# A transformer layer on eight cores: projections spread evenly between attention steps, the softmax product on VectorE, and value and sum matmuls in tiles of 64 columns

## The diff under test

Projections are handed out by a new plan. Values and sums become four matmuls per step, each into 64 partitions: two for the values of both heads in bank `pX[0]`, two for the sums in `pX[1]`. `vbuf` holds values alone. ScalarE takes Ln straight from the bank of sums, VectorE copies the bank of values and later multiplies.

```diff
 def fill_plan():
-    cost = []
+    cost, need = [], []
     for n, (gi, kt) in enumerate(STEPS):
         h = GROUPS[gi][1]
-        cost.append(0.1 + 0.9 * (512 - first_col(h, kt)) / 512 + (1.8 if n == LAST[gi] else 0.0))
-    until = FIRST[31] - 3
-    total = sum(cost[:until])
-    plan, pos, spent = [], 16, 0.0
+        cost.append(0.1 + 0.9 * (512 - first_col(h, kt)) / 512 + (1.2 if n == LAST[gi] else 0.0))
+        need.append(max([16] + [16 * (JOB_AT[("q",) + GROUPS[gj]] + 1) for gj in range(32) if FIRST[gj] <= n + 3]))
+    plan, pos, want = [], 16, 16.0
     for n, (gi, kt) in enumerate(STEPS):
-        spent += cost[n]
-        want = 16 + (16 * NQKV - 16) * min(1.0, spent / total)
-        for gj in range(32):
-            if FIRST[gj] <= n + 3:
-                want = max(want, 16 * (JOB_AT[("q",) + GROUPS[gj]] + 1))
-        ahead = min(gi + NQ - 1, 31)
-        want = min(want, 16 * (JOB_AT[("q",) + GROUPS[ahead]] + 1), 16 * NQKV)
-        if n >= FIRST[30] + 7:
-            want = max(pos, 16 * NQKV) + 4
-        want = max(pos, int(want))
-        plan.append([(x // 16, x % 16) for x in range(pos, want)])
-        pos = want
+        rate, ahead = 0.0, 0.0
+        for m in range(n, NS):
+            ahead += cost[m]
+            rate = max(rate, (need[m] - pos) / ahead)
+        want = max(want, pos) + rate * cost[n]
+        last = min(gi + NQ - 1, 31)
+        top = min(16 * (JOB_AT[("q",) + GROUPS[last]] + 1), 16 * NQKV)
+        if n >= FIRST[30] + 7 and need[n] == 16 * NQKV:
+            want, top = max(pos, 16 * NQKV) + 4, 16 * (NQKV + 16)
+        stop = max(pos, need[n], min(int(want + 0.5), top))
+        plan.append([(x // 16, x % 16) for x in range(pos, stop)])
+        pos = stop
...
         def values(n):
...
             if kt == 0 and gi >= 1:
-                t.wait_ge(ve_dr, 2 * gi)
+                t.wait_ge(ve_dr, gi)
+                t.wait_ge(sc_ln, gi)
...
             for a in range(2):
-                i = t.matmul(pX[a][:, c0:512], v4[:, kt, 2 * (p // 4) + a, :], e3[n % NE][:, a, c0:512],
+                t.matmul(pX[0][64 * a:64 * a + 64, c0:512], v4[:, kt, 2 * (p // 4) + a, :], e3[n % NE][:, a, c0:512],
+                         start=(kt == 0), stop=(kt == 4 * h + 3))
+            for a in range(2):
+                i = t.matmul(pX[1][64 * a:64 * a + 64, c0:512], ones128[:, 0:64], e3[n % NE][:, a, c0:512],
                              start=(kt == 0), stop=(kt == 4 * h + 3))
             i.then_inc(pe_pv, 1)
...
         def reciprocal(gi):
-            s.wait_ge(ve_dr, 2 * gi + 2)
+            s.wait_ge(pe_pv, LAST[gi] + 1)
             if gi >= 2:
-                s.wait_ge(gp_att, 2 * gi - 2)
+                s.wait_ge(ve_att, gi - 1)
             rec = rec_t[gi % 2]
-            s.activation(out=rec[0:64, :], in_=xa_t[gi % 2][64:128, :], func=AF.Ln).then_inc(sc_ln, 1)
-            s.activation(out=rec[64:128, :], in_=xb_t[gi % 2][0:64, :], func=AF.Ln).then_inc(sc_ln, 1)
-            s.wait_ge(sc_ln, 2 * gi + 2)
+            s.activation(out=rec[:, :], in_=pX[1], func=AF.Ln).then_inc(sc_ln, 1)
+            s.wait_ge(sc_ln, gi + 1)
             s.activation(out=rec[:, :], in_=rec[:, :], func=AF.Exp, scale=-1.0).then_inc(sc_rec, 1)
...
-                if LAST[gi] + 3 == n:
+                if LAST[gi] + 2 == n:
                     reciprocal(gi)
...
         def drain(gi):
             v.wait_ge(pe_pv, LAST[gi] + 1)
             if gi >= 2:
-                v.wait_ge(gp_att, 2 * gi - 2)
+                v.wait_ge(ve_att, gi - 1)
             v.tensor_copy(out=xa_t[gi % 2][:, :], in_=pX[0]).then_inc(ve_dr, 1)
-            v.tensor_copy(out=xb_t[gi % 2][:, :], in_=pX[1]).then_inc(ve_dr, 1)
+
+        def apply(gi):
+            p, h = GROUPS[gi]
+            v.wait_ge(sc_rec, gi + 1)
+            v.wait_ge(ve_dr, gi + 1)
+            v.tensor_tensor(out=at3[:, p, 512 * h:512 * h + 512], in0=xa_t[gi % 2][:, :],
+                            in1=rec_t[gi % 2][:, :], op=ALU.mult).then_inc(ve_att, 1)
...
+            for gi in range(32):
+                if LAST[gi] + 5 == n:
+                    apply(gi)
...
-        def apply(gi):
-            p, h = GROUPS[gi]
-            g.wait_ge(sc_rec, gi + 1)
-            for a, src in ((0, xa_t), (1, xb_t)):
-                rows = slice(64 * a, 64 * a + 64)
-                g.tensor_tensor(out=at3[rows, p, 512 * h:512 * h + 512], in0=src[gi % 2][rows, :],
-                                in1=rec_t[gi % 2][rows, :], op=ALU.mult).then_inc(gp_att, 1)
```

More of the change, by code:

```diff
@@ L242, in build_program @@
     kbuf = at("kbuf", 96 * KB, 4 * T, BF16)
-    vbuf = at("vbuf", 104 * KB, 64 * 128, BF16)
+    vbuf = at("vbuf", 104 * KB, 64 * 64, BF16)
     e_t = [at(f"e{k}", (120 + 2 * k if k < 4 else 182 + 2 * (k - 4)) * KB, 1024, BF16) for k in range(NE)]
@@ L249, in build_program @@
     xa_t = [at(f"xa{k}", (192 + 2 * k) * KB, 512, F32) for k in range(2)]
-    xb_t = [at(f"xb{k}", (196 + 2 * k) * KB, 512, F32) for k in range(2)]
     r_t = [at("r0", 128 * KB, 16 * 512, F32), at("r1", 96 * KB, 16 * 512, F32)]
@@ L329, in build_program @@
     ve_scl, ve_k, ve_f, ve_mask, ve_dr = sem("ve_scl"), sem("ve_k"), sem("ve_f"), sem("ve_mask"), sem("ve_dr")
+    ve_att = sem("ve_att")
     ve_mean1, ve_msq1, ve_var1 = sem("ve_mean1"), sem("ve_msq1"), sem("ve_var1")
@@ L334, in build_program @@
         sem("ve_y"))
-    gp_ones, gp_att, gp_rb, gp_sub = sem("gp_ones"), sem("gp_att"), sem("gp_rb"), sem("gp_sub")
+    gp_ones, gp_rb, gp_sub = sem("gp_ones"), sem("gp_rb"), sem("gp_sub")
     xb = xbuf.rearrange("p (t n) -> p t n", t=16)
@@ L341, in build_program @@
     v4 = vbuf.rearrange("p (t g n) -> p t g n", t=8, g=8)
-    vpair = vbuf.rearrange("p (t g n) -> p t g n", t=8, g=4)
+    v3 = vbuf.rearrange("p (t n) -> p t n", t=8)
     e3 = [e.rearrange("p (a n) -> p a n", a=2) for e in e_t]
@@ L386, in job @@
                     if m == 0:
-                        t.wait_ge(gp_att, 64 if h == 1 else 2 * (GROUP_AT[(15, 0)] + 1))
+                        t.wait_ge(ve_att, 32 if h == 1 else GROUP_AT[(15, 0)] + 1)
             if h == 1 and kind != "o" and k in (0, 8):
@@ L450, in tensor_program @@
             job(0, k)
-        t.wait_ge(sc_v, 8)
-        t.wait_ge(gp_ones, 4)
+        t.wait_ge(sc_v, 4)
+        t.wait_ge(gp_ones, 2)
         for n in range(NS + 2):
@@ L466, in sums1 @@
                 if h == 0:
-                    t.wait_ge(ve_dr, 64)
+                    t.wait_ge(ve_att, 32)
                 else:
@@ L622, in scalar_program @@
             s.wait_ge(pe_kv0, 4 + kt + 1)
-            src = bank[4 + kt].rearrange("p (g a d) -> p g a d", g=4, a=2)
-            s.copy(out=vpair[:, kt, :, 0:64], in_=src[:, :, 0, :]).then_inc(sc_v, 1)
-            s.copy(out=vpair[:, kt, :, 192:256], in_=src[:, :, 1, :]).then_inc(sc_v, 1)
+            s.copy(out=v3[:, kt, :], in_=bank[4 + kt]).then_inc(sc_v, 1)
         def reciprocal(gi):
-            s.wait_ge(ve_dr, 2 * gi + 2)
+            s.wait_ge(pe_pv, LAST[gi] + 1)
             if gi >= 2:
-                s.wait_ge(gp_att, 2 * gi - 2)
+                s.wait_ge(ve_att, gi - 1)
             rec = rec_t[gi % 2]
-            s.activation(out=rec[0:64, :], in_=xa_t[gi % 2][64:128, :], func=AF.Ln).then_inc(sc_ln, 1)
-            s.activation(out=rec[64:128, :], in_=xb_t[gi % 2][0:64, :], func=AF.Ln).then_inc(sc_ln, 1)
-            s.wait_ge(sc_ln, 2 * gi + 2)
+            s.activation(out=rec[:, :], in_=pX[1], func=AF.Ln).then_inc(sc_ln, 1)
+            s.wait_ge(sc_ln, gi + 1)
             s.activation(out=rec[:, :], in_=rec[:, :], func=AF.Exp, scale=-1.0).then_inc(sc_rec, 1)
@@ L652, in square1 @@
             if h == 0 and m == 0:
-                s.wait_ge(gp_att, 64)
+                s.wait_ge(ve_att, 32)
             if 16 * h + m >= 2:
@@ L752, in take @@
             elif kind == "v":
-                src = pF[j % 2].rearrange("p (g a d) -> p g a d", g=4, a=2)
-                v.tensor_copy(out=vpair[:, m, :, 0:64], in_=src[:, :, 0, :])
-                v.tensor_copy(out=vpair[:, m, :, 192:256], in_=src[:, :, 1, :]).then_inc(ve_f, 1)
+                v.tensor_copy(out=v3[:, m, :], in_=pF[j % 2]).then_inc(ve_f, 1)
             else:
@@ L770, in drain @@
             if gi >= 2:
-                v.wait_ge(gp_att, 2 * gi - 2)
+                v.wait_ge(ve_att, gi - 1)
             v.tensor_copy(out=xa_t[gi % 2][:, :], in_=pX[0]).then_inc(ve_dr, 1)
-            v.tensor_copy(out=xb_t[gi % 2][:, :], in_=pX[1]).then_inc(ve_dr, 1)
+        def apply(gi):
[4 more added lines that the diff above has]
+                            in1=rec_t[gi % 2][:, :], op=ALU.mult).then_inc(ve_att, 1)
         take(0)
-        for n in range(NS + 2):
+        for n in range(NS + 6):
             if n < NS:
@@ L780, in vector_program @@
                         take(j)
-            if n >= 2:
+            for gi in range(32):
+                if LAST[gi] + 5 == n:
+                    apply(gi)
+            if 2 <= n < NS + 2:
```

(12 more changed lines are left out.)

## What the kernel has to compute

```python
def _L0_attn_ref(hidden_states, cu_seqlens, Wq, Wk, Wv, Wo):      # 32 heads of 64, 8 KV heads
    q = (hidden_states @ Wq.T).reshape(B, Q, NUM_HEADS, HEAD_DIM)
    k = jnp.repeat((hidden_states @ Wk.T).reshape(B, Q, NUM_KV_HEADS, HEAD_DIM), rep, axis=2)
    v = jnp.repeat((hidden_states @ Wv.T).reshape(B, Q, NUM_KV_HEADS, HEAD_DIM), rep, axis=2)
    scores = jnp.einsum('bqhd,bkhd->bhqk', q, k) / np.sqrt(HEAD_DIM)
    scores = jnp.where(mask, scores, neg)                          # causal, in segments of 1024
    probs = jax.nn.softmax(scores, axis=-1)
    out = jnp.einsum('bhqk,bkhd->bqhd', probs, v).reshape(B, Q, -1)
    return out @ Wo.T

x = _layernorm(x + _L0_attn_ref(x, ...))
x = _layernorm(x + _L0_ffn_ref(x, ...))    # Hadamard transform, up and gate 2048 -> 8192, silu * up,
                                           # Hadamard transform, down 8192 -> 2048
```

## The kernel as it stood

| | before |
|---|---|
| median of 3 runs | 2124.72 us (2123.05 to 2459.84) |
| the profiled execution, its own time | 2125.42 us |
| its span, slowest core | 2123.8 us |
| TensorE busy | 1915.9 us, 90% |
| ScalarE, VectorE, GpSimd busy | 482.4, 405.8, 286.3 us |
| value matmuls (L426), 384 | 116.1 us busy, 75.6 us idle before them |
| score matmuls (L411), 384 | 79.1 us busy, 4.7 us idle before them |
| Q, K, V projection matmuls with `wq` (L398), 512 | 123.1 us busy |
| exponential (L644), 192 | 151.4 us busy |
| product on GpSimd (L923), first of two groups of 32 | 40.2 us busy, 1255 ns each |

### Its profile

The page is one execution under the profiler, slowest core; times in us unless marked ns, Lnnn a source line. Parts: engine busy times, 40 slices in busy tenths (PEclk is TensorE's granted clock), DMA queues, the critical chain, the costliest instruction groups (busy, mean ns, idle before and its releaser), DMA issues.

```text
span 2123.8 us, 23999 instructions; the slowest of 8 cores (2113.4 to 2123.8 us)
## 1 busy us (share of the span) xinstructions
PE 1915.9 (90%) x8640; PEld 813.0 (38%) x8640; DVE 405.8 (19%) x624; ACT 482.4 (23%) x707; POOL 286.3 (13%) x388
## 2 busy tenths in 40 slices
PE   6878877789586799999999999999998999999994
PEld 2322222234232344444444444444443444444441
DVE  0222222322525101010101101010105200000008
ACT  0355455551122211111111111111114100000000
POOL 3122222222514000000000000000000000000000
PEclk9988888889898899999999999999999999999997
DMA  9314442050636798878887888778893255554434
GB/s 150 57 29 62 68 67 40 11 154 5 99 70 98 107 112 95 93 94 88 98 90 93 91 97 92 88 96 94 93 100 40 48 87 90 90 84 77 81 64 159
DMA packets 82545, 177.98 MB, mean 84 GB/s; under 512 B 9568, under 2 KB 42464, under 8 KB 82432
## 3 DMA queue, kind: packets, MB, share of 16 engines
q0 software_dynamic: 40032, 130.29, 46.6%
q1 hardware_dynamic: 42400, 46.16, 13.2%
HBM read 273.01 MB, written 12.58 MB: 134 GB/s over the span
## 4 chain that ended last, share of the span: by engine, by line
PE 80%; DMA 5%; DVE 5%; issue 4%; ACT 2%; POOL 2%; DVEq 0%; ACTq 0%; SPq 0%; POOLq 0%
PE ps L535 20%; PE ps L549 20%; PE ps L611 19%; PE ps L398 11%; PE ps L426 4%; DMA zin<-zst 4%; PE ps L411 2%; DVE zmix L846 2%; DMA wkv<-wkv 2%; ACT e L644 1%; PE ps L519 1%; POOL r L954 1%; DVE e L765 1%; PE ps L565 1%; DVE yt L874 1%
## 5 line engine op out<-in xcount | busy, mean ns | idle before, releaser
L535 PE MATMUL ps<-xm,wslot 128*128 128x512 bf16 x2048 | 468.7, 382 | 1.2 <-DVE xm L817 1.2
L549 PE MATMUL ps<-xm,wslot 128*128 128x512 bf16 x2048 | 467.6, 381 | 0.0
L611 PE MATMUL ps<-zmix,wslot 128*128 128x512 bf16 x2048 | 457.1, 379 | 0.9 <-DVE zmix L846 0.9
L535 PEld LDWEIGHTS ps<-xm,wslot 128*128 128x128 bf16 x2048 | 200.8, 98 | 245.2 <-issue 6.0
L549 PEld LDWEIGHTS ps<-xm,wslot 128*128 128x128 bf16 x2048 | 200.6, 98 | 243.0 <-issue 3.2
L611 PEld LDWEIGHTS ps<-zmix,wslot 128*128 128x128 bf16 x2048 | 199.9, 98 | 243.3 <-issue 1.8
L841 DVE SCALAR_TENSOR_TENSOR hact<-ps,fmisc,silu 128x512 bf16<-128x512 f32 x128 | 96.1, 751 | 804.5 <-ACT silu L703 804.5
L644 ACT ACTIVATE e<-ps 128x1024 bf16<-128x1024 f32 x192 | 151.4, 806 | 186.6 <-PE ps L411 184.2
L426 PE MATMUL ps<-e,vbuf 128*128 128x512 bf16 (+3 forms) x384 | 116.1, 393 | 75.6 <-DVE e L765 56.9
L703 ACT ACTIVATE silu<-ps,fmisc 128x512 f32<-128x512 f32 x128 | 87.9, 687 | 353.0 <-PE ps L549 353.0
L689 ACT CAST zt<-ps 128x512 bf16<-128x512 f32 x128 | 74.9, 585 | 369.5 <-PE ps L519 362.9
(11 more groups left out here) (86 smaller groups left out, 950.0 us busy)
## 6 DMA issues: line engine op xcount, KB each, us to landing
wslot<-wu POOLq DMA_DIRECT2D x68, 512.0 KB, 10.9
wslot<-wg POOLq DMA_DIRECT2D x68, 512.0 KB, 8.6
wslot<-wd POOLq DMA_DIRECT2D x64, 512.0 KB, 5.9
zmix<-zt SPq DMA_DIRECT2D x256, 64.0 KB, 8.2
wq<-wq POOLq DMA_DIRECT2D x16, 512.0 KB, 6.1
wo<-wo POOLq DMA_DIRECT2D x16, 512.0 KB, 7.8
r<-x SPq DMA_DIRECT2D x8, 1024.0 KB, 12.1
y<-yt SPq DMA_DIRECT2D x32, 256.0 KB, 3.5
```

Source lines behind the costliest of these rows:

```text
L535: mm = t.matmul(pU[i % 2], w93[at_u % SLOTS][:, k, :], xm3[half][:, k, :], start=(k == 0), stop=(k == 15))
L549: mm = t.matmul(pG[i % 2], w93[at_g % SLOTS][:, k, :], xm3[half][:, k, :], start=(k == 0), stop=(k == 15))
L611: mm = t.matmul(pU[d % 2], w93[at_d % SLOTS][:, v % 16, :], z3[half][:, v, :], start=(v == 0), stop=(v == 63))
```

## A guess before measuring

TensorE sets the pace in attention, but not fully, with waits for mask and exponential. 2124.7 - 56 (waits) + 19 (shape changes) - 8 (clock) = 2080 us, range 2042 to 2122.

## On the chip

Faster: a run takes 3.1% less time than it did.

The changed kernel takes 2061.08 us (median of 3 runs, 2056.41 to 2061.45) against 2124.72 us: ratio 0.9694, 95% interval 0.9676 to 0.9711, some 64 us less. Ratios and intervals compare fast runs alone, since in some executions of these kernels the cores of a die run slower at a lower clock; medians take in every run and lie up to 1 us higher for it.

The account below looks back on a forecast made before the run.

Parts of the forecast that it names:

- 56 us of waits off: Attention: of 72.7 us that value matmuls waited for mask and exponential, about 56 us go.
- 19 us of shape changes on: Attention steps: projections no longer share the values' tile shape, one more change in nearly all 192 steps, 0.1 us each.
- 8 us by the clock: TensorE in attention: fewer gaps raise the granted clock from 0.82 towards 0.93; 8 us counted as saved.
- 22 us for a rise to 0.90: TensorE in attention: on some 280 us of work, a clock rise to 0.90 would give 22 us; only 8 counted.
- exponential and mask have time to finish: Attention steps: with three or four projection matmuls in each, waits of 56.9 us (mask) and 15.8 us (exponential) mostly go.
- 0.5 us for each of 32 group ends: Ends of attention groups: the wait kept in the forecast out of the 72.7 us of waits.
- The 64-column tiles overlap: Value and sum matmuls: two 64-column tiles overlap like two 64-row tiles, so four matmuls take the time of two.
- The rival: Value and sum matmuls: tiles run one after another, 63 us more, half the waits stay, about 2171 us; slower: chance 0.09.
- The product on VectorE: Group ends: the product moved from GpSimd takes the place of VectorE's second copy and is off the path.

## Review

### Why the prediction was right, and which of its terms were mis-sized

The prediction was 2080 us with a range of 2042 to 2122; measured were 2061.08 us. Its direction and range held, but its sum (56 us of waits off, 19 us of shape changes on, 8 us by the clock) had one term far too small and one too large. The two misses have opposite signs, so that the sum came within 19 us owes something to luck.

**The main cause of the gain is the even spread of the projections.** The kernel before with the new plan alone took 2071.19 us, ratio 0.9742, 2.6% of the 3.1%. It does two things. It lifts TensorE's granted clock in attention from 0.86 to 0.97, with which the same matmuls took 29 us less (busy 330.4 to 301.4 us), and it takes 20.5 us of idle time away. The rest of the change (tiles, one copy and one Ln per group, the product on VectorE) is the smaller part: without the plan it brings 1.9% (2083.33 us), and on top of the plan 10 us, where the plan on top of the rest brings 22 us.

**The clock was the mis-sized term.** The prediction counted 8 us, though it worked out 22 us for a rise to 0.90 (280 us of work at 0.82 would be 25 us shorter at 0.90). In the whole change it is some 40 us, an estimate: the stretch from 50 us to the last value matmul got 57.5 us shorter, waits account for 39 us (79.0 to 40.0 us, without the two of 1.3 and 0.9 us that both kernels have), and changes of shape with the slightly longer value and sum matmuls add some 22 us, so 57.5 - 39 + 22 = 40.5. The plan alone bears the size out, with 29 us for 11 points of clock where the whole change has 14 points, 0.86 to 1.00, which would make 37 us. That the clock follows the gaps, and not some other part of the change, is shown by a kernel from which nothing was taken: one useless full matmul in each of the 144 steps without projections raised it to 0.95, and 31 us of added work cost nothing (ratio 0.9997). Of the 31 us, 17 came back by the clock and 13 fell into time in which TensorE had stood still. The prediction took an average of 0.82 as it stood, and 0.93 as the most to be had. The average is a mixture of 1.00 and 0.50: after a slice with 2.19 us of work in 5 us, TensorE ran at half speed for some 10 us.

**The waits were over-counted, by the wait behind casts.** 56 us should have gone, 39 us did. The prediction held that with a few projection matmuls in every step exponential and mask have time to finish, and left 0.5 us for each of 32 group ends, 16 us. For the exponential that came true: its 15.8 us are gone. The group ends cost less than allowed, 14 waits for the mask behind the copy of the values and 7.2 us. What it put at nothing is another wait for the mask. VectorE also casts each finished projection out of PSUM (0.69 us), and a mask that is due meanwhile stands behind that cast, so that the value matmuls wait up to 1.21 us in the changed kernel: 31 waits and some 28 us in the kernel before, 27 waits and 27.3 us in the changed one. Neither the plan nor the tiles touch it: with the plan alone it is 28 waits and some 30 us.

**Changes of tile shape cost what was predicted:** three projections took 0.75 us before 64-column tiles and 0.66 us before full-width ones, 0.09 us for each of 191 steps, some 17 us, against the 19 us forecast. Not in the sum were the 0.02 to 0.03 us by which four matmuls outlast two, some 5 us in 192 steps.

**The 64-column tiles overlap, as predicted.** Four full-width matmuls take 0.56 us to the start of the next scores, where two took 0.54 us. The rival, 63 us for tiles that run one after another, didn't come about. (Its 144 full-width steps are 96 steps of 512 columns and 96 narrower ones that add up to 48.) With the tiles taken out of the changed kernel it took 2068.53 us, 7 us more. The stretch up to the last values got 12.5 us longer on the slowest core: 25 us of waits come back at the group ends, some 22 us of shape changes and longer pairs go, and the clock was 0.97 in place of 1.00. So the tiles are no gain in matmul time; they pay because one copy and one Ln then serve both heads.

**The product on VectorE is worth nothing, as predicted.** With it back on GpSimd the kernel took 2058.61 us, ratio 0.9695 against 0.9694.

The parts don't add up: the plan alone brings 2.6%, all the rest without the plan 1.9% (2083.33 us, ratio 0.9808), together 3.1% and not 4.5%. The idle time does add up: 20.5 us go with the plan alone, 19.2 us with the rest alone, 38.7 us with both. The busy time doesn't: 29.0 us and 8.8 us less, but 18.8 us with both. One reason is that the extra changes of shape come where projections stand next to tiles, in 48 steps with the old plan and in 191 with the new one, which is 143 x 0.09 = 13 us. The other is probably that the clock can be won back only once: on the slowest core 0.97 with the plan alone, 0.91 with the rest alone, 1.00 with both.

What remains open: how far the shorter group ends lift the clock by themselves, and the last 6 us of the 63.9 us of span, which lie outside the stretch up to the last value matmul. The clock doesn't explain them: in the 150 us behind that stretch it was 0.89 in the kernel before (460 to 610 us) and 0.90 in the changed one (410 to 560 us).

### What to carry to other kernels

When two kinds of work share TensorE and one of them waits for other engines, spread the other evenly between its steps; bursts leave gaps, and here a gap cost its own length and often the half clock on the work behind it. Read the granted clock in slices of a few microseconds before pricing it: the average of 0.86 here was time at 0.50 mixed with time at 1.00. Splitting a matmul into column tiles cost next to nothing where the tiles overlapped (0.56 us for four, 0.54 us for two), but each change of tile shape cost about 0.1 us, so it pays only for what it makes possible elsewhere, here one copy and one Ln per group in place of two. Before counting a wait as gone, look at what stands ahead of the awaited instruction in its engine's queue: 27 of the 35.5 us that were left stood behind the casts of projections, which an even plan spreads but doesn't make fewer.

### What the runs showed of the hardware that was not expected

- Useless work can be free. One extra 128x512 matmul in 144 steps (31 us) left the kernel's time unchanged: the clock went from 0.86 to 0.95, which gave back 17 us, and 13 us fell into idle time. A second one in each step lifted it no further to speak of, and the kernel took 14 us more than the kernel before. Less idle time didn't always mean a higher clock: 51.5 of 432.5 us idle went with 0.93 where the added matmuls stood in some steps and bursts remained, 61.1 of 362.5 us with 0.97 where the projections were spread.
- The clock of one program differs by core where it is near the edge: with the old plan and the new tiles, cores 0 and 1 had 0.97 and 0.91 over attention and spans of 2064.9 and 2081.4 us. With the even plan all eight lay between 0.97 and 1.00.
- VectorE's masks slow down beside GpSimd's product: 355 ns in the mean and up to 1145 ns with the changed kernel's product back on GpSimd (386 and 1190 ns in the kernel before), 285 ns in the mean and at most 294 ns with the product on VectorE. It did not show in the time. GpSimd took 1261 ns for the product of 128 partitions and 1255 ns for that of 64.
